# Row gather of a memory layer: two picks per head through the hardware queues of SyncE and ScalarE instead of one through SyncE's

**Profiler page.** How to read it: one execution, slowest core, us unless ns; L and a number is a source line. 1 busy time by engine, 2 the same in 40 slices (tenths; PEclk the granted TensorE clock), 3 DMA queues, 4 the chain that set the end, 5 groups by cost and what they waited for, 6 DMA issues and landing times.

```text
span 10266.0 us, 163591 instructions
## 1 busy us (share of the span) xinstructions
PE 7439.8 (72%) x29040; PEld 5667.5 (55%) x29040; DVE 5529.6 (54%) x23699; ACT 4097.4 (40%) x12195; POOL 7657.9 (75%) x8074
## 2 busy tenths in 40 slices
PE   6777767777777776777777677677777767677666
PEld 4555555555555555555555555555555555555554
DVE  5555564555555555555555555555555555555543
ACT  3434444344344443434444344343443444334323
POOL 3777777777777777777777777777777777777777
PEclk7988988888888888888889888888888888889888
DMA  2333333333333333333333333333333333333333
GB/s 78 107 107 113 107 113 108 110 110 107 113 108 112 108 107 113 108 114 107 107 113 108 113 107 107 113 107 113 108 107 113 107 113 107 107 113 108 108 107 102
DMA packets 466597, 1114.77 MB, mean 109 GB/s; under 512 B 165395, under 2 KB 198675, under 8 KB 465172
## 3 DMA queue, kind: packets, MB, share of 16 engines
q0 software_dynamic: 387072, 1057.48, 35.5%
q1 hardware_dynamic: 78484, 46.56, 1.7%
HBM read 1099.19 MB, written 4.19 MB: 107 GB/s over the span
## 4 chain that ended last, share of the span: by engine, by line
POOL 60%; issue 22%; PE 8%; DVE 6%; ACT 1%; DMA 1%; POOLq 1%; SPq 0%; DVEq 0%; ACTq 0%
POOL rows L333 60%; PE bank L469 3%; PE bank L482 1%; PE bank L383 1%; DMA rows<-table,row_i 1%; DVE pick L974 1%; DVE pick L977 1%; DVE row_f L980 1%; PE bank L444 1%; PE bank L412 0%; ACT diag L666 0%; DVE att L809 0%; PE bank L402 0%; PE bank L485 0%; PE bank L414 0%
## 5 line engine op out<-in xcount | busy, mean ns | idle before, releaser
L333 POOL DMA_INDIRECT rows<-table,row_i x8064 | 7656.6, 949 | 2591.1 <-issue 2576.5
L469 PE MATMUL bank<-rows,diag 128*128 128x256 f32 x16128 | 4445.2, 440 | 1504.0 <-DMA rows<-table,row_i 1472.9
L469 PEld LDWEIGHTS bank<-rows,diag 128*128 128x128 f32 x16128 | 3599.6, 226 | 2317.3 <-issue 1138.7
L666 ACT ACTIVATE diag<-ident,wgt 128x128 f32<-128x128 f32 x8192 | 2441.0, 389 | 3.4 <-DVE wgt L988 3.4
L672 ACT ACTIVATE kv<-bank 128x256 f32<-128x256 f32 x512 | 195.9, 383 | 4420.4 <-PE bank L469 4420.4
L932 DVE MAX8 half<-bank 128x8 f32<-128x128 f32 x1024 | 254.2, 290 | 2321.6 <-PE bank L454 2309.9
L482 PE MATMUL bank<-kT,qT 128*128 128x128 f32 (+3 forms) x1024 | 467.6, 545 | 198.2 <-DVE kT L1006 198.2
L679 ACT ACTIVATE prob<-bank,nrow 128x128 f32<-128x128 f32 (+3 forms) x512 | 270.2, 528 | 729.1 <-DVE nrow L994 729.1
L974 DVE TENSOR_TENSOR pick<-bank,pos 128x864 f32<-128x864 f32 x512 | 541.4, 1057 | 17.6
L977 DVE TENSOR_TENSOR pick<-pick,bank 128x864 f32<-128x864 f32 x512 | 539.4, 1054 | 17.7
L980 DVE TENSOR_REDUCE row_f<-pick 128x16 f32<-128x864 f32 x512 | 539.1, 1053 | 17.7
(11 more groups left out here) (133 smaller groups left out, 8139.8 us busy)
## 6 DMA issues: line engine op xcount, KB each, us to landing
last_rows<-table SPq DMA_DIRECT2D x16384, 1.0 KB
rows<-table,row_i POOLq DMA_INDIRECT x8064
adj_sb<-adjT SPq DMA_DIRECT2D x16, 1024.0 KB, 6.0
xb<-x_in SPq DMA_DIRECT2D x16, 256.0 KB
out<-yb SPq DMA_DIRECT2D x15, 256.0 KB, 3.0
w_sb<-w SPq DMA_DIRECT2D x2, 1024.0 KB
last_i<-row_i SPq DMA_DIRECT2D x128, 0.5 KB, 2.1
rows<-wpkT SPq DMA_DIRECT2D x1, 512.0 KB
```

The source lines that it names most:

```text
L333: pool.indirect_dma_start(rows[:, GROUP * ring + k, :], None, table, bass.IndirectOffsetOnAxis(ap=row_i[:, par, t, GROUP * g + k:GROUP * g ...
L469: last = mm(kv_ps[:, 0:2 * D], diag[:, t % 2, k, :], row, start=(k == 0), stop=(k == TOPK - 1))
L666: last = A(diag[:, t % 2, k, :], ident[:, :], ACT.Copy, scale=wgt[:, par, t, k:k + 1])
```

**Timings so far.**

| what | us |
|---|---|
| median of 3 runs | 10271.84 (10267.05 to 10273.18) |
| the profiled execution: its time, its span | 10267.83, 10266.0 |
| busy: PE, DVE, ACT, POOL | 7439.8, 5529.6, 4097.4, 7657.9 |
| granted clock of TensorE, share of full speed | 0.855 |

**Task.**

```python
kv_scores, indices = _pk(x, Wq_pk, pk_keys)            # [16, 512, 8 heads, 16 picks]
ind = indices + (arange(HEADS) * NUM_KV)[None, None, :, None]
k = einsum('bnhk,bnhkd->bnhd', kv_scores, keys_table[ind])
v = einsum('bnhk,bnhkd->bnhd', kv_scores, values_table[ind])
attn = softmax(where(causal, einsum('bihd,bjhd->bhij', q, k), neg))
out = einsum('bhij,bjhd->bhid', attn, v)
return out.reshape(b, n, HEADS * DIM) @ Wo
```

**Change tried.** SyncE and ScalarE fetch two slots of each head, the last two of its fourth tile, and GpSimd issues 62 transfers for it instead of 63. The 256 rows go partition by partition, two rows to each: SyncE takes those of partitions 0 to 87 (176 rows, 11 chunks of 16), ScalarE those of 88 to 127 (80 rows, 5 chunks). VectorE multiplies the row numbers by the 1024 bytes of a row and writes the products as integers; each of the two engines brings its part into a buffer on one partition, loads 16 at a time into registers and uses each as the byte offset into the table. ScalarE's chunks stand in its program between the diagonals of the next tile and the copy of this tile's sum: one chunk in the first tile, two in the second, two in the third.

```diff
-LAST = NT * TOPK - 1
-CHUNK = 32
-CHUNKS = P // CHUNK
+SINGLE = 2
+LAST = NT * TOPK - SINGLE
+ROW_BYTES = 4 * 2 * D
+CHUNK = 16
+SP_CHUNKS = 11
+ACT_CHUNKS = SINGLE * P // CHUNK - SP_CHUNKS
+ACT_FIRST = SP_CHUNKS * CHUNK // SINGLE
+ACT_CHUNKS_OF_TILE = [(0,), (1, 2), (3, 4), ()]
...
+        table_bytes = table.bitcast(mybir.dt.uint8).rearrange("a b -> (a b)").unsqueeze(0)
+        last_rows_bytes = last_rows[:, :, :, :].bitcast(mybir.dt.uint8)
...
-            def last_indices(H, par):
+            def last_addresses(H, par):
                 sp.wait_ge(row_ready, NT * (H + 1))
                 sp.sem_inc(turn_sp, 1)
-                sp.dma_start(last_i[0:1, par, :], row_i[:, par, NT - 1, TOPK - 1:TOPK],
-                             allow_slow_non_contiguous=True).then_inc(last_i_in, 16)
-                sp.wait_ge(last_i_in, 16 * (H + 1))
+                sp.dma_start(sp_at[0:1, par, :], last_at[0:ACT_FIRST, par, :],
+                             allow_slow_non_contiguous=True).then_inc(sp_at_in, 16)
+                sp.wait_ge(sp_at_in, 16 * (H + 1))
...
             def last_chunk(par, c):
-                _, picks = nc.values_load_multi_w_load_instructions(
-                    last_i[0:1, par, c * CHUNK:(c + 1) * CHUNK], engines=(mybir.EngineType.SP,),
-                    min_val=0, max_val=NKV - 1, skip_runtime_bounds_check_because="picked from NKV rows")
-                for r, pick in enumerate(picks):
-                    p = c * CHUNK + r
-                    sp.dma_start(last_rows[p:p + 1, par, :], table[ds(pick, 1), :]).then_inc(last_in[par], 16)
+                _, at = nc.values_load_multi_w_load_instructions(
+                    sp_at[0:1, par, c * CHUNK:(c + 1) * CHUNK], engines=(mybir.EngineType.SP,),
+                    min_val=0, max_val=(NKV - 1) * ROW_BYTES,
+                    skip_runtime_bounds_check_because="picked from NKV rows")
+                for r in range(CHUNK):
+                    p, k = divmod(c * CHUNK + r, SINGLE)
+                    sp.dma_start(last_rows_bytes[p:p + 1, par, k, :],
+                                 table_bytes[:, ds(at[r], ROW_BYTES)]).then_inc(last_in[par], 16)
...
                             for k in range(GROUP):
-                                if GROUP * ring + k == LAST:
+                                if GROUP * ring + k >= LAST:
                                     continue
...
                     if slot == LAST:
-                        pe.wait_ge(last_in[par], 16 * P * (pair + 1))
-                    row = last_rows[:, par, :] if slot == LAST else rows[:, slot, :]
+                        pe.wait_ge(last_in[par], 16 * SINGLE * P * (pair + 1))
+                    row = rows[:, slot, :] if slot < LAST else last_rows[:, par, slot - LAST, :]
...
+            def last_addresses(H, par):
+                act.wait_ge(row_ready, NT * (H + 1))
+                act.sem_inc(turn_act, 1)
+                act.dma_start(act_at[0:1, par, :], last_at[ACT_FIRST:P, par, :],
+                              allow_slow_non_contiguous=True).then_inc(act_at_in, 16)
+
+            def last_chunk(H, par, c):
+                if c == 0:
+                    act.wait_ge(act_at_in, 16 * (H + 1))
+                    act.sem_inc(turn_act, 1)
+                    act.wait_ge(kv_group, RING * H + 1)
+                    act.sem_inc(turn_act, 1)
+                _, at = nc.values_load_multi_w_load_instructions(
+                    act_at[0:1, par, c * CHUNK:(c + 1) * CHUNK], engines=(mybir.EngineType.Activation,),
+                    min_val=0, max_val=(NKV - 1) * ROW_BYTES,
+                    skip_runtime_bounds_check_because="picked from NKV rows")
+                for r in range(CHUNK):
+                    p, k = divmod(SP_CHUNKS * CHUNK + c * CHUNK + r, SINGLE)
+                    act.dma_start(last_rows_bytes[p:p + 1, par, k, :],
+                                  table_bytes[:, ds(at[r], ROW_BYTES)]).then_inc(last_in[par], 16)
...
+                        if t == 0:
+                            last_addresses(H, h % 2)
                         if t + 1 < NT:
                             diagonals(H, h % 2, t + 1)
+                        for c in ACT_CHUNKS_OF_TILE[t]:
+                            last_chunk(H, h % 2, c)
                         copy_kv(H, h % 2, t)
...
+                if t == NT - 1:
+                    V.tensor_scalar(last_at[:, par, :], row_f[:, TOPK - SINGLE:TOPK], float(ROW_BYTES), None,
+                                    ALU.mult)
                 V.tensor_copy(row_i[:, par, t, :], row_f[:, :]).then_inc(row_ready, 1)
```

More of the change, by code:

```diff
@@ L120, in program @@
         rows = sb("rows", [P, LAST, 2 * D])
-        last_rows = sb("last_rows", [P, 2, 2 * D])
-        last_i = sb("last_i", [1, 2, P], U32)
+        last_rows = sb("last_rows", [P, 2, SINGLE, 2 * D])
+        last_at = sb("last_at", [P, 2, SINGLE], U32)
+        sp_at = sb("sp_at", [1, 2, SP_CHUNKS * CHUNK], U32)
+        act_at = sb("act_at", [1, 2, ACT_CHUNKS * CHUNK], U32)
         diag = sb("diag", [P, 2, TOPK, P])
@@ L166, in program @@
         PK_BANKS = (0, 3, 5, 7)
-        turn_pool, turn_dve, turn_sp = sem("turn_pool"), sem("turn_dve"), sem("turn_sp")
+        turn_pool, turn_dve, turn_sp, turn_act = sem("turn_pool"), sem("turn_dve"), sem("turn_sp"), sem("turn_act")
         graph_weights_in, weights_in = sem("graph_weights_in"), sem("weights_in")
@@ L192, in program @@
         row_in = [sem(f"row_in{i}") for i in range(RING)]
-        last_i_in = sem("last_i_in")
+        sp_at_in, act_at_in = sem("sp_at_in"), sem("act_at_in")
         last_in = [sem(f"last_in{par}") for par in range(2)]
@@ L274, in last_chunk @@
             def last_chunk(par, c):
-                _, picks = nc.values_load_multi_w_load_instructions(
-                    last_i[0:1, par, c * CHUNK:(c + 1) * CHUNK], engines=(mybir.EngineType.SP,),
-                    min_val=0, max_val=NKV - 1, skip_runtime_bounds_check_because="picked from NKV rows")
-                for r, pick in enumerate(picks):
-                    p = c * CHUNK + r
-                    sp.dma_start(last_rows[p:p + 1, par, :], table[ds(pick, 1), :]).then_inc(last_in[par], 16)
+                _, at = nc.values_load_multi_w_load_instructions(
[6 more added lines that the diff above has]
+                                 table_bytes[:, ds(at[r], ROW_BYTES)]).then_inc(last_in[par], 16)
             def batch(b, first, last):
                 for h in range(NH):
-                    last_indices(NH * b + h, h % 2)
-                    for c in range(CHUNKS):
+                    last_addresses(NH * b + h, h % 2)
+                    for c in range(SP_CHUNKS):
                         last_chunk(h % 2, c)
-                        if (h, c) == (0, 0):
+                        if (h, c) == (0, 1):
                             if not last:
@@ L291, in batch @@
                                 store_y(b - 1)
-                        if (h, c) == (0, 1) and not last:
+                        if (h, c) == (0, 3) and not last:
                             load_x(b + 1)
```

**Forecast.** GpSimd's row transfers were taken to bound the kernel: 10272 us less 128 x 1.25 = 160 us gives 10112 us; with some loss from the helping engines, likeliest 10130 us, range 10090 to 10560.

**After the run.** About level: a run takes 0.15% less time than it did.

| what | us |
|---|---|
| before, median of 20 runs | 10272.58 (10267.05 to 10273.99) |
| changed, median of 20 runs | 10260.55 (10235.25 to 10273.12) |
| ratio, 95% interval | 0.9985 (0.9978 to 0.9991) |
| the profiled execution: its time, its span | 10262.42, 10260.2 |

A forecast was written before the change was run, and what follows sets the result against it.

The forecast's parts named there:

- What bounds the kernel: GpSimd's gather of table rows sets the end: 8064 indirect transfers, 63 a head, 1.25 us apart, 10080 of 10266 us.
- the forecast floor: One issue per head taken from GpSimd, 128 x 1.25 us = 160 us, leaves 10112 us if the helping engines keep up.
- The price of a row: On SyncE, byte addresses remove the multiplication, perhaps the move: 0.28 to 0.35 us a row instead of 0.43.
- The step that failed: SyncE's 60 to 75 us fits a head of 77.5 us; ScalarE is close; a few tens of us lost on 10112.
- ScalarE's slack: ScalarE idles 34.5 us a head before the copy of kv; its 80 rows add about 25 to 32 us a head.
- The way to the other side: ScalarE's rows cost as much as SyncE's today, 40 us a head: about 84 us a head, 10700 us; chance of slower 0.33.

**Why the prediction was wrong.**

The prediction was 10130 us, range 10090 to 10560, chance 0.61 of faster by over 0.2%. The time, 10260.55 us, lies inside the range; it is faster by 0.15%, where a gain of 1.4% was forecast.

**What bounds the kernel: right.** GpSimd's 63 issues a head, 1.25 us apart, paced it. With 62 issues, and with 128 of the 256 rows of the two picks not fetched at all, the kernel took 10106.82 us; the forecast floor was 10112. One reading was too strong: next to GpSimd's 60% the chain of the kernel before has 22% of issue time, which is not "nearly all the rest"; TensorE holds 8% and VectorE 6%.

**The price of a row: right.** The fused register operation went, the move stayed; SyncE's row fell from 0.43 us (0.42 over a whole head of the kernel before, reckoned as after the change: (59.85 - 3 x 2.12) / 128) to 0.33 us, its stream of 176 rows with loads and address fetch came to 74.6 us a head (forecast 60 to 75). With one pick a head, byte addresses alone left the time as it was (10267.72 us, ratio 1.0, interval 0.999 to 1.0009). The five chunks of ScalarE took about 33 us a head (6.6 us for one and 13.1 us for each pair, from the start of the load to the end of the last issue), just over the 25 to 32 that was forecast. The forecast had the register loads inside its price of a row and named none for them; 16 registers took 1.23 us, 11 loads 13.5 us of SyncE's head. The Trainium skill's page "DMA: Bandwidth & Descriptors", section "Latency and other measured facts", puts the floor of such a load at about 600 ns. The traces allow less: 16 registers in 1230 ns after the change and 32 in 2121 ns before it leave (2 x 1230 - 2121) = 339 ns for an empty one, if the time grows evenly with the count. That is an estimate: no run loaded fewer than 16 registers.

**The step that failed: that it is enough if each engine fits into GpSimd's 77.5 us by itself, so that only "a few tens of us" are lost.** The forecast weighed SyncE's stream against a head of GpSimd and ScalarE's rows against TensorE's slack, each alone. Each does fit. With ScalarE's 80 rows left out, SyncE's whole stream cost 4 us (10110.37 us); with SyncE cut to 128 rows, ScalarE's whole part cost 6 us (10112.43 us). Together they cost 154 us over the 10106.82 us with both cut. This is the main cause of the small gain: two row streams that each have only 2 to 3 us of a head to spare hang on one another. SyncE can't begin a head's stream before VectorE has the row numbers of its fourth tile; these wait for three tiles of the head before, of which ScalarE's issues lengthen the first two (by 6.8 us together); and those tiles wait for the attention of the head before them, which can't begin before SyncE's rows of that head have landed. The price isn't paid in every head: on average the row numbers of the fourth tile come no later after the last copy of the head before than in the kernel before (73.0 us against 73.9), but during the first, the second and the seventh head of a graph they come about 4 us later. In one graph that was followed head by head the two streams took 628.5 us against GpSimd's 620: in its first two heads 13 us too much, in the last two 5, and SyncE, at its least time of about 75 us a head, won back only 9 in the four between. So GpSimd comes to wait for row numbers, 153.5 us against 14.0 with both streams cut, and its place at the end is lost: its share of the last chain fell from 60% to nothing, SyncE's sequencer took 37%, ScalarE's 12%.

Two runs bear on the ring without taking a row away. Moving ScalarE's last two chunks from the third tile to the fourth, where the row numbers of the fourth tile need not wait for them, took the kernel to 10175.24 us, 85 us less, and GpSimd's wait for row numbers to 80.9 us. Dropping SyncE's wait for the landing of a graph's store, 77.8 us in all and in the first head's stream, took it to 10216.06 us, about 50 us less when each time is set against the kernel before in the same session, and that wait to 100.9 us. The two edits were not run together, so it is not shown that their gains add up. Nor is the rest of the 154 us split: with the chunks late, TensorE waited 1077 us for the last rows. In 80 of the 128 heads the last of these to be issued were ScalarE's own late ones, with 535 of the 1077 us; the rest lies in heads where SyncE's were the last, and SyncE itself still had to wait for row numbers 56 times. What of the remaining 68 us is which stays open.

TensorE's clock is a part of the ring that no run separates. The granted clock was 0.844 of full speed with both streams and 0.867 to 0.871 with either or both cut. At the first head of the graph that was followed it fell to 1.2 GHz within TensorE's pause of 6.3 us for SyncE's rows, and the attention's first scores ran at it. Over all heads the score matmuls (L493) took 623 ns on average, against 519 with both streams cut:

```profile
L493 PE MATMUL bank<-kT,qT 128*128 128x128 f32 (+3 forms) x1024 | 540.0, 623 | 184.3 <-DVE kT L1045 184.3
...
L493 PE MATMUL bank<-kT,qT 128*128 128x128 f32 (+3 forms) x1024 | 442.1, 519 | 189.8 <-DVE kT L1042 189.8
```

From the copy of the fourth sum to the copy of the attention's output it took 15.1 us on average against 14.0. With SyncE cut to 128 rows it took 14.8 us and the kernel was at GpSimd's floor all the same, so this alone doesn't set the time; how much of the 154 us comes through it stays open.

**ScalarE's slack: mis-sized.** The forecast set its 25 to 32 us of row issues against its 34.5 us a head of idle time before the copy of the sum, and expected a few tens of us to be lost in all. But the first three tiles have to hold the chunks as they are placed, and a wait in the fourth tile is no room for them. With one chunk of 16 rows moved from SyncE to ScalarE the kernel took 10638.76 us, slower by 3.56%, and SyncE was not in the last chain at all: by an estimate from that time and the 10106.82 us, ScalarE had about 2 us a head left, not the 6 that a chunk needs.

**The way to the other side: nearly this, by another path.** The forecast had ScalarE's rows overrun TensorE's slack if 80 of them cost 40 us a head, as SyncE's did, and put the kernel at 10700 us then. They cost less, about 0.3 us between their starts and 33 us a head, and an overrun still came, from the two streams together. With 96 rows on ScalarE, some 39 us a head, the kernel took 10638.76 us, close to that price.

**Contention played no part that can be seen in the issue.** SyncE's 128 rows took 51.34 us in one head with ScalarE issuing beside it and 50.70 us in one without; over all heads, from the first row to the last, both means are 52 us. "Trainium Kernel Development and Optimization" of the Trainium skill, under "Key Constraints", says that transfers issued from several queues run on the same DMA engines, and that more issuers only save the issue time. The trace agrees on the issue time: two issuers did their work side by side at the single price, and what was lost lay in their waits. That the DMA engines are the same is not shown by any run here.

**What to carry to other kernels.**

When work is moved from a bounding engine to two others, it is not enough that each has room for its share in a period: follow the waits from one helper to the other, over as many heads as the buffers allow, and add the two shares along that ring. A test for such a ring is to cut each helper alone: if either cut gives the whole gain, the price belongs to neither, and the place of the work matters as much as its amount. An engine that issues transfers in its program order delays whatever stands behind them, here the copy that opens the next tile; put the issues behind the signals that others wait for.

**What the runs showed of the hardware.**

A row transfer issued by ScalarE's sequencer took 214 ns against 225 ns on SyncE, and the issues ran while ScalarE's last activations of the same tile were still busy: in the tile shown above the first issue began at 5014.48 us, and diagonals were written until 5016.68. The price of a load of registers was mostly in its count: 1.23 us for 16, 2.12 us for 32, so halving the chunk cost little.
